# Graph layers: 28 of 832 tiles of seven passes are brought row by row by SyncE and ScalarE

### What does this kernel compute?

```python
# layer 1, twice: graph convolution, weights ew and degrees
msg = h[src] * norm[:, None];  agg = segment_sum(msg, dst)
# layer 2: attention over the edges of each node
scores = sum(Q[dst] * k_t, -1) / sqrt(d) * mu[edge_type]
out = segment_sum(V[src] * softmax_by_dst(scores)[:, None], dst)
# layer 3: graph convolution with weights 1
out = segment_sum(h[src] * norm[:, None], dst) + bias
# layer 4: edge attention of 8 heads with a gate, five hops, feed-forward
for _ in range(HOPS):
    agg = segment_sum(f[src] * a[..., None], dst)
    f = (1.0 - ALPHA) * agg + ALPHA * feat0
```

### Which lines change?

A pass is now cut into laps of eight turns. From the second lap on, in five turns of a lap the last tile of the turn isn't gathered by GpSimd: SyncE and ScalarE bring its 128 rows one by one, each by a DMA of its own whose address is a register loaded from a list of source numbers in SBUF, a lap ahead, into five buffers of one tile. That makes 28 tiles in a pass. SyncE issues 36 rows in a turn, ScalarE 352 in a lap. The source numbers of GpSimd's gathers come a whole turn at a time, two turns ahead. The weights of the first two passes are multiplied on VectorE, by one operation for a group. The flags of equal neighbours are made at the start of the second pass and no longer in the projection before the attention; their copy for each head is stored turn by turn by SyncE in the first attention stage instead of by ScalarE at the start of the third pass. In `attend_phase` VectorE's steps stand in another order, and two reductions are folded into the multiplications ahead of them. In the degree sums GpSimd writes its one-hots as float32, and TensorE reads their upper halves.

```diff
+LAP = 8
+MEALS = TURNS // LAP
+REST = TURNS - MEALS * LAP
+LONE_TURN = (1, 4, 0, 3, 7)
+LONE = len(LONE_TURN)
+ROWS_AT_ONCE = 24
+SP_SHARE = 32
+def lap_turns(engine, body, behind=None):
+    for n in range(LAP):
+        body(0, n, False)
+    if behind is not None:
+        behind(0)
+    with engine.Fori(1, MEALS - 1) as lap:
+        for n in range(LAP):
+            body(lap, n, False)
+        if behind is not None:
+            behind(lap)
+    for lap in range(MEALS - 1, MEALS + 1):
+        for n in range(LAP if lap < MEALS else REST):
+            body(lap, n, lap == MEALS)
+        if behind is not None:
+            behind(lap)
+def lone_tile(lap, n):
+    if isinstance(lap, int) and lap == 0:
+        return None
+    return LONE_TURN.index(n) if n in LONE_TURN else None
...
+        lone = sb("lone", [P, LONE, F])
+        lines = sb("lines", [1, LONE, MEALS, P], I32)
+        idx = sb("idx", [P, 2, RING, GT], I32)
...
+        full, whole = 16 * GT, 16 * P
+        lap_full = LAP * full - 16 * LONE
+        def fetched_by(lap, n, k):
+            if k < RING - 1:
+                return (lap * LAP + n) * full + full
+            if isinstance(lap, int) and lap == 0:
+                return n * full + full
+            part = sum(full - 16 if m in LONE_TURN else full for m in range(n + 1))
+            return lap * lap_full + (LAP * full - lap_full + part)
+        def consumed(lap, x):
+            return lap * LAP * RING + LONE_TURN[x] * RING + RING + RING
+        def pick(engine, kind, x, lap, first, end):
+            _, nodes = nc.values_load_multi_w_load_instructions(
+                lines[0:1, x, bass.ds(lap, 1), first:end].rearrange("o l p -> o (l p)"), engines=(kind,),
+                min_val=0, max_val=N_NODES - 1,
+                skip_runtime_bounds_check_because="a source is a node's number, and the padding is 0")
+            for i, node in enumerate(nodes):
+                engine.dma_start(lone[first + i:first + i + 1, x, :], table[bass.ds(node, 1), :]
+                                 ).then_inc(lone_fetched[x], 16)
...
+            pace = (2 * P + SP_SHARE) // LAP
+            def body(lap, n, rest):
+                turn = lap * LAP + n
+                if not (rest and n >= REST - 2):
+                    sp.wait_ge(summed, turn * RING + RING + RING)
+                    sp.dma_start(idx[:, n % 2, :, :].rearrange("p k u -> p (k u)"),
+                                 env.ins["src_turns"][bass.ds(turn + 2, 1), :, :].rearrange("a p u -> (a p) u")
+                                 ).then_inc(idx_loaded[n % 2], 16)
+                if rest:
+                    return
+                first_lap, last_lap = isinstance(lap, int) and lap == 0, isinstance(lap, int) and lap == MEALS - 1
+                a, b = n * pace, (n + 1) * pace
+                for i, (x, size) in enumerate(((2, P), (3, P), (4, SP_SHARE))):
+                    first, end = max(a - i * P, 0), min(b - i * P, size)
+                    if first < end and not (last_lap and LONE_TURN[x] >= REST):
+                        if first == 0 and not first_lap:
+                            sp.wait_ge(summed, consumed(lap, x))
+                        for part in range(first, end, ROWS_AT_ONCE):
+                            pick(sp, mybir.EngineType.SP, x, lap, part, min(end, part + ROWS_AT_ONCE))
+            lap_turns(sp, body)
...
+            def fetch(lap):
+                if isinstance(lap, int) and lap == MEALS:
+                    return
+                first_lap, last_lap = isinstance(lap, int) and lap == 0, isinstance(lap, int) and lap == MEALS - 1
+                for x, begin in ((0, 0), (1, 0), (4, SP_SHARE)):
+                    if last_lap and LONE_TURN[x] >= REST:
+                        continue
+                    if not first_lap:
+                        act.wait_ge(summed, consumed(lap, x))
+                    for first in range(begin, P, ROWS_AT_ONCE):
+                        pick(act, mybir.EngineType.Activation, x, lap, first, min(P, first + ROWS_AT_ONCE))
+            lap_turns(act, lambda lap, n, rest: None, fetch)
+        @block.gpsimd
+        def _(pool):
+            def body(lap, n, rest):
+                turn = lap * LAP + n
+                for k in range(RING):
+                    hold(pool, env, summed, turn * RING + k + 1)
+                    if k == 0:
+                        hold(pool, env, idx_loaded[n % 2], lap * (LAP // 2 * 16) + (n // 2 * 16 + 16))
+                    for u in range(GT):
+                        if (k, u) == (RING - 1, GT - 1) and lone_tile(lap, n) is not None:
+                            continue
+                        nc.gpsimd.indirect_dma_start(
+                            rows[:, k, u, :], None, table,
+                            bass.IndirectOffsetOnAxis(ap=idx[:, n % 2, k, u:u + 1], axis=0)).then_inc(fetched[k], 16)
+            lap_turns(pool, body)
...
+                        lhsT = lone[:, x, :] if x is not None and u == GT - 1 else rows[:, k, u, :]
...
+            def weighed(v, first_tile, count):
+                if scale == "heads":
+                    v = v.rearrange("p u (h d) -> p (u h) d", d=DH)
+                    w = env.W[:, bass.ds(first_tile * HEADS, count * HEADS)]
+                else:
+                    w = env.eweight[:, bass.ds(first_tile, count)]
+                return nc.vector.tensor_tensor(v, v, w.unsqueeze(2).to_broadcast([P, v.shape[1], v.shape[2]]), ALU.mult)
+            def scale_rows(lap, n, k):
+                if scale is None:
+                    return
+                t = ((lap * LAP + n) * RING + k) * GT
+                x = lone_tile(lap, n) if k == RING - 1 else None
+                count = GT if x is None else GT - 1
+                dve.wait_ge(fetched[k], fetched_by(lap, n, k))
+                ins = weighed(rows[:, k, 0:count, :], t, count)
+                if x is not None:
+                    dve.wait_ge(lone_fetched[x], lap * whole)
+                    ins = weighed(lone[:, x:x + 1, :], t + count, 1)
+                ins.then_inc(scaled, 1)
...
+                    if not gated and k == 1 and is_group(g):
+                        for kind in range(2):
+                            sp.dma_start(
+                                env.headflags[kind, bass.ds(T * TURN * HEADS, TURN * HEADS), :].rearrange(
+                                    "(t h) w -> t h w", h=HEADS),
+                                env.rowflags[kind, bass.ds(T * TURN, TURN), :].unsqueeze(1).to_broadcast(
+                                    [TURN, HEADS, FLAGW])).then_inc(repeated, 16)
...
-                        linked(V.tensor_tensor(back_mine[:, :, :], back, own, ALU.mult))
+                        for side in range(2):
+                            ins = V.scalar_tensor_tensor(out=back_mine[:, side, :], in0=back[:, side, :], scalar=1.0,
+                                                         in1=of_tile[:, :], op0=ALU.mult, op1=ALU.mult,
+                                                         accum_out=carried[:, side:side + 1])
+                        linked(ins)
...
-                        linked(V.tensor_reduce(carried[:, :], back_mine[:, :, :], AX.X, ALU.add))
+                        linked(V.scalar_tensor_tensor(out=top[:, :], in0=max_flags[:, P + 1:2 * P + 1],
+                                                      scalar=carried[:, 0:1], in1=top[:, :], op0=ALU.add, op1=ALU.max))
...
-        onehot = sb("onehot", [P, 2, RING, GT, P], BF16)
+        onehot = sb("onehot", [P, 2, RING - 1, GT, P], BF16)
+        wide_onehot = sb("wide_onehot", [P, 2, GT, P])
...
-                    ins = nc.gpsimd.tensor_scalar(onehot[:, turn % 2, 3, u, :], env.iota[:, :], low[:, t:t + 1], None,
+                    ins = nc.gpsimd.tensor_scalar(wide_onehot[:, turn % 2, u, :], env.iota[:, :], low[:, t:t + 1], None,
...
+                                places = wide_onehot[:, turn % 2, u, :].bitcast(BF16)[:, 1::2]
...
-        aggregate_phase(nc, env, env.Htab, "edge", None, False)
+        aggregate_phase(nc, env, env.Htab, "edge", False)
         node_phase(nc, env, "conv1")
-        aggregate_phase(nc, env, env.Htab, "edge", None, False)
+        aggregate_phase(nc, env, env.Htab, "edge", False, "make")
         node_phase(nc, env, "conv2")
 
```

More of the change, by code:

```diff
@@ L229, in sem @@
             return env.semaphore(name + tag)
[L231 to L239, removed]
+        rows = sb("rows", [P, RING, GT, F])
+        lone = sb("lone", [P, LONE, F])
+        lines = sb("lines", [1, LONE, MEALS, P], I32)
+        idx = sb("idx", [P, 2, RING, GT], I32)
         onehot = sb("onehot", [P, RING, GT, P])
-        taken = sb("taken", [P, RING, GT, M], BF16) if columns is not None else None
         ready_mark = sb("ready_mark", [P, 1])
@@ L244, in aggregate_phase @@
         iota_near = ctx.enter_context(nc.psum_tensor("iota_near" + tag, [P, P], F32))
-        iota_copied = sem("iota_copied")
-        idx_loaded = [sem(f"idx_loaded{k}") for k in range(RING)]
```

(152 more changed lines are left out.)

169 lines of the change are left out of this document (45 added, 124 removed).

### Where does the old version spend its time?

One profiled execution on the slowest core, in us unless ns is written; L12 is line 12 of the kernel. 1 busy time (PEld: TensorE's weight loads), 2 busy tenths in 40 slices (PEclk: granted clock), 3 DMA queues, 4 the chain that ended last, 5 costly groups with the idle time before them and its releaser, 6 DMA issues. The chain is left out here.

```text
span 11000.1 us, 143666 instructions
## 1 busy us (share of the span) xinstructions
PE 5242.0 (48%) x24370; PEld 4408.2 (40%) x24370; DVE 5464.8 (50%) x16435; ACT 2442.1 (22%) x6679; POOL 7362.6 (67%) x7801
## 2 busy tenths in 40 slices
PE   1344434448677734443677744443444344434445
PEld 1333333334566623332566643333333333333333
DVE  6333333344677733334688864444444444444444
ACT  4222222223677710002565520000000000000002
POOL 6777677760677737772677747776777677767772
PEclk9999955559677755555777755555555555555556
DMA  1222222214555552221666632222222222222221
GB/s 38 54 53 53 55 53 53 53 43 183 171 159 158 154 111 53 53 53 46 163 170 169 169 93 53 53 53 57 53 53 53 57 53 53 53 57 53 53 53 37
DMA packets 929429, 880.41 MB, mean 80 GB/s; under 512 B 430854, under 2 KB 773488, under 8 KB 922770
## 3 DMA queue, kind: packets, MB, share of 16 engines
q0 software_dynamic: 266240, 603.67, 20.7%
q1 hardware_dynamic: 649460, 252.82, 9.0%
q10 hardware_dynamic: 13344, 20.50, 0.9%
HBM read 779.39 MB, written 117.36 MB: 82 GB/s over the span
## 5 line engine op out<-in xcount | busy, mean ns | idle before, releaser
L355 PE MATMUL sums<-onehot,rows 128*128 128x128 f32 x11648 | 3016.9, 441 | 4390.3 <-DVE rows L370 2492.4
L355 PEld LDWEIGHTS sums<-onehot,rows 128*128 128x128 f32 x11648 | 2593.1, 328 | 4814.7 <-DVE rows L370 2680.7
L289 POOL DMA_INDIRECT rows<-Ftab,idx x3328 | 3146.9, 946 | 1059.5 <-issue 1003.5
L289 POOL DMA_INDIRECT rows<-Htab,idx x2496 | 2360.4, 946 | 892.9 <-issue 643.2
L398 DVE TENSOR_TENSOR acc<-acc,sums 128x128 f32 x5824 | 1672.9, 287 | 2426.8 <-PE sums L355 1847.7
L370 DVE TENSOR_TENSOR rows<-rows,W 128x512 f32<-128x512 f32 x832 | 575.9, 692 | 1878.8 <-DMA rows<-Ftab,idx 1878.8
L552 POOL DMA_INDIRECT big<-Ktab,idx x832 | 792.6, 953 | 567.7 <-DMA idx<-kidx_groups 315.9
L552 POOL DMA_INDIRECT big<-FTtab,idx x832 | 815.7, 980 | 470.2 <-issue 237.6
L84 DVE TENSOR_TENSOR onehot<-iota_near,dloc 128x512 f32<-128x512 f32 x1456 | 993.9, 683 | 0.2
L316 ACT ACTIVATE rows<-rows,eweight 128x128 f32<-128x128 f32 x1664 | 531.2, 389 | 1567.1 <-DMA rows<-Htab,idx 1567.1
L1315 ACT COPY staged<-acc 128x512 f32 (+1 forms) x28 | 17.3, 618 | 3282.6 <-PEq L1353 3224.3
(11 more groups left out here) (252 smaller groups left out, 5044.0 us busy)
## 6 DMA issues: line engine op xcount, KB each, us to landing
win<-Dtab SPq DMA_DIRECT2D x832, 68.0 KB
win<-Qtab SPq DMA_DIRECT2D x832, 64.0 KB
rows<-Ftab,idx POOLq DMA_INDIRECT x3328
Ktab<-kv SPq DMA_DIRECT2D x49, 1024.0 KB
rows<-Htab,idx POOLq DMA_INDIRECT x2496
idx<-in_src_groups SPq DMA_DIRECT2D x1664, 2.0 KB
headflags<-rowflags ACTq DMA_DIRECT2D x2, 10010.0 KB, 94.5
big<-Ktab,idx POOLq DMA_INDIRECT x832
```

What stands on the lines that cost most here:

```text
L289: nc.gpsimd.indirect_dma_start(rows[:, k, u, :], None, table, bass.IndirectOffsetOnAxis(ap=idx[:, k, u:u + 1], axis=0)).then_inc(fetched[k ...
L355: ins = nc.tensor.matmul(sums[:, k % BANKS, u, :], lhsT=rows[:, k, u, :], rhs=onehot[:, k, u, :], start=True, stop=True)
```

### How long did it take before?

| what | value |
|---|---|
| median of three runs | 10997.34 us (10993.81 to 10997.35) |
| profiled execution | 11001.91 us, span 11000.1 us |
| busy: TensorE, VectorE, ScalarE, GpSimd | 5242.0, 5464.8, 2442.1, 7362.6 us |
| gathers of the seven passes | 3328 + 2496, mean 946 ns, busy 3146.9 + 2360.4 us |
| gathers of the two attention layers | 832 of mean 953 ns, 832 of mean 980 ns |
| granted TensorE clock, mean | 0.628 |

### What happened to the run time?

Run time went down by 2.9%.

The changed kernel takes 10678.13 us (median of four runs, 10676.13 to 10680.17), against 10997.35 us before: ratio 0.971, 95% interval 0.9693 to 0.9727, so about 319 us less. The page of the profile after has these lines that answer to the table of before: busy time by engine, the groups of GpSimd's gathers, and the DMA issues of the single rows.

A forecast was written before the change was run, and what follows sets the result against it. The prediction took GpSimd's gathers, one every 1.25 us, to bound the seven passes. From 10997 us it took 245 for gathers and 30 for attention and one-hots, added 20 for late rows: 10742, rounded to 10740 us, range 10660 to 10930.

The forecast's parts named there:

- the step on which the forecast rested: Seven aggregation passes: GpSimd starts a gather every 1.25 us, so 28 fewer per pass save 35 us each, 245 us overall.
- 18.9 us of SyncE's issue: SyncE's queue in the passes: 36 rows at 0.51 us plus 0.5 us just fit a turn of about 19.3 us.
- The strongest counter-case: SyncE's queue: 0.60 us a row, 22 us a turn, passes about 80 us longer, kernel 11550 us; slower had 0.14.
- The 20 us that the sum set aside for late rows: Aggregation passes: rows brought by SyncE and ScalarE may come late, adding 20 us to the kernel.
- moving the scaling of the rows by their weights to VectorE would cost nothing: Passes: scaling four tiles takes 0.69 us where a group lasts 5 us, so the move from ScalarE costs nothing.
- 10 us for both attention stages: Attend stages: also a gather every 1.25 us, so reordered vector work gives no more than 10 us.
- Float32 one-hots: Degree sums: GpSimd's bf16 one-hots are busy 186.8 us; wide float32 output may be quicker, put at 20 us.
- the main term: Seven aggregation passes: 28 gathers fewer in each at 1.25 us, 245 us saved.

### Why was the prediction right?

**Main cause.** GpSimd's gathers set the length of the seven passes over the edges, one gather every 1.25 us, and the change takes 28 of 832 away in each. This is the step on which the forecast rested, and it held. With all 832 tiles gathered by GpSimd again, and everything else as changed, the kernel went from 10678.1 to 10928.2 us, and the seven passes from 7066.7 to 7302.8 us. That is 236 us of the 319 us gained; the forecast had 28 x 1.25 us x 7 = 245 us for it. The early indices (the source numbers of a whole turn of 16 tiles in one load) and the laps of eight turns alone gave the six passes without a copy beside them nothing: without the rows they lasted 1041 to 1049 us, where they had lasted 1040 us before.

**Whether the rows come in time.** The forecast took a row at 0.51 us from the spacing of larger loads (64 KB) and counted 18.9 us of SyncE's issue into a turn of 19.3 us. With register loads a row took SyncE 0.50 us, a turn's index load and 36 rows 18.3 us, and ScalarE's 1888 rows took 917 us of a pass of 1005 us. The strongest counter-case, 0.60 us a row and passes 80 us longer, did not come about. The 20 us that the sum set aside for late rows were not needed: no two gathers of a pass are more than 0.33 us apart. The reserve is small, though. In 140 of 329 turns less than 0.5 us lies between SyncE's last row and its next index load. With 20 MB of copies put ahead of ScalarE's rows in the third pass, one row issue was stuck for 65.2 us, TensorE later waited 72.3 us in four waits for row buffers, and that pass grew from 1005.2 to 1028.4 us.

**The passes' gain is a little below 28 x 1.25 us.** Six of them got shorter by 23.7 to 32.2 us instead of 35 us, and the third by 35 us besides what the copy had cost it. The forecast said that moving the scaling of the rows by their weights to VectorE would cost nothing and did not see what follows. Some gathers last up to 1.47 us instead of 0.95 us, and up to 4.03 us at the start of the second convolution pass, where VectorE makes the flags. Timeline of the changed kernel, in two hop passes, VectorE's scaling and the gather that starts within it:

```profile
8623.20 0.69 DVE L427 TENSOR_TENSOR rows<-rows,W 128x512 f32<-128x512 f32 x1 [2.88 <-DMA rows<-Ftab,idx]
8623.51 1.20 POOL L387 DMA_INDIRECT rows<-Ftab,idx  x1 [0.30 <-issue]
...
7160.02 0.69 DVE L427 TENSOR_TENSOR rows<-rows,W 128x512 f32<-128x512 f32 x1 [2.17 <-DMA rows<-Ftab,idx]
7160.07 1.46 POOL L387 DMA_INDIRECT rows<-Ftab,idx  x1 [0.30 <-issue]
```

The first gather starts 0.31 us into a scaling of 0.69 us and ends 0.25 us late; the second starts 0.05 us into it and ends 0.51 us late: what was left of the scaling (0.38 and 0.64 us), less 0.13 us. In the third hop pass after, 44 of 804 gathers start while a scaling runs. 13 of them are stretched, and no other gather is. Another 24 start within 0.04 us of the scaling's start; there the gather keeps its 0.95 us and it is the scaling that lasts longer, by up to 0.07 us. The last 7 start in its last 0.13 us, and nothing is late. In a hop pass of before at most 1 of 832 started so, as scaling and gathers kept step. The third convolution pass, which scales nothing, has no stretched gather. All stretches of the seven passes add up to 28.7 us, and 245 - 28.7 = 216 us is close to the 214 us that the passes gained without the copy's share.

The move of the scaling is only part of this: in the hop passes VectorE did the scaling before the change too, and with all tiles gathered by GpSimd again the hop passes still have stretched gathers. Why scaling and gathers fell out of step there was not tested. The Trainium skill, page "SBUF — State Buffer", section "SBUF: two separate sides", says that VectorE and GpSimd share a pair of SBUF ports under an exclusive lock, that a VectorE operation with two SBUF inputs contends for it only with a GpSimd operation that reads SBUF, and that whichever starts first holds it for its whole instruction. The scaling reads two SBUF tensors, and a gather's source numbers lie in SBUF; the trace agrees for a scaling that starts first, with 0.25 and 0.51 us. It does not agree for a gather that starts first: a scaling that began 0.17 us into a gather before the change took its usual 0.69 us. That the stretched gathers come from this lock was not tested by a run that moves the scaling.

**What the forecast left out.** Three terms were missed or mis-sized, and beyond what the forecast had for these stretches they gave some 80 us of the gain:
- The third convolution pass got 68.2 us shorter, not 35. Before, the copy of the neighbour flags for each head (20 MB) ran beside its first 100 us and the gathers had gaps of up to 7.4 us, 33 us in all. The cause was late index loads: in the trace of before each of the ten gapped gathers starts 0.8 us after the landing of its group's source numbers, whose loads took 8.9 to 11.4 us beside the copy and 1.6 us after it. With the copy put back into the changed kernel the DMA engines were as full (share 1.08), yet the gaps of that stretch shrank to three of 0.6 to 1.75 us: the source numbers now come by one load a turn in place of four, issued 15.2 us instead of 11.4 us before the gather that needs it. A run with the old index loads alone was not made.
- The second attention stage got 38.5 us shorter, where the forecast allowed 10 us for both attention stages because gathers start every 1.25 us in the first. The second stage was not at that pace: 1125.6 us are 1.35 us a gather. Putting back ScalarE's old order, with its table loads right before the activations that need them, cost 13.6 us, VectorE's old order 10.0 us, both together 25.5 us; in gaps between the gathers alone, both together brought back 37.8 of the 43.3 us that the stage had lost. The first attention stage, at 1.27 us a gather, got 5 us longer with the stores of the flags' copy that it took over (1060.4 us, and 1054.1 us without these stores).
- The stretch from the second pass to the attention got 17.8 us shorter, 7.7 us of it within the projection's 49 blocks and 8.5 us between the last of them and the first gather, with the flags no longer made there. This is read from the traces; no run put the flags back.

**What it counted too high.** Float32 one-hots were to save 20 us in the degree sums. GpSimd took 917 ns for one where it had taken 918 ns in bf16, and the stretch up to the first gather got 3.6 us shorter. The 20 us that it set aside for late rows were not needed either, so these two errors nearly cancel, by luck.

**Sum.** Forecast: -245 - 30 + 20 = -255 us. By the traces: passes -214, the third pass's gaps -33, attention stages -33, projection stretch -18, start -4, other stretches -20, in all -322 us. (The passes gained 214 us and not 236, because without the rows they are 22 us longer than before, the copy's gaps left aside.) The direction and the main term held; the time of 10678 us fell near the low end of the range because the misses mostly went the same way. One agreement is luck: the seven passes together got 247.6 us shorter, almost the 245 us forecast, because the 33 us that the copy had cost made up for the 28.7 us of stretched gathers.

### What carries over to other kernels?

Where one engine issues a transfer per fixed interval and nothing else is near its pace, taking k transfers off it is worth about k intervals (236 of 245 us here), if the engines that take them over have queue time left: count their issue time per item against the new, shorter period, and keep long transfers out of those queues. Price each stage by its own interval per item, not by that of its neighbour: the attention stage at 1.35 us a gather had 38 us to give, the one at 1.27 us none. Count what such an engine waits for beside other traffic too: index loads of 2 KB, issued 11 us ahead, took 1.6 us alone and up to 11.4 us beside a copy of 20 MB.

### What was not expected of the hardware?

One row of 512 B, with its share of the register loads, costs SyncE 0.50 us and ScalarE 0.49 us of queue time, ScalarE's waits included (0.41 and 0.37 us from one row to the next, median), close to the 0.51 us between two window loads of 64 KB. A row DMA behind 20 MB of copies in the same queue was held for 65.2 us at its issue, while GpSimd's gathers beside it kept their 1.25 us but for three gaps of at most 1.75 us. A gather that starts inside a VectorE operation on two SBUF tensors lasted up to 1.47 instead of 0.95 us; in the third hop pass one that starts within 0.04 us of that operation's start kept its 0.95 us, and the operation took up to 0.07 us longer.
